# A graph kernel: nodes normalised ahead of the projection loop, stores of the preparation moved into it, last products spread to four positions from the end

### What is the reference?

```python
def _mlp2(h, W1, b1, W2, b2):
    return relu(relu(h @ W1 + b1) @ W2 + b2)

h = maximum(_layernorm(x), 0.0)
row, col = src, dst
edge_in = concatenate([h[col], edge_attr], axis=1)            # 128 wide
out_mask = (row < col)[:, None]
in_mask = (row > col)[:, None]
flow_out = segment_sum(_mlp2(edge_in, Wo1, bo1, Wo2, bo2) * out_mask, row)
flow_in = segment_sum(_mlp2(edge_in, Wi1, bi1, Wi2, bi2) * in_mask, row)
flow = concatenate([flow_in, flow_out], axis=1)               # 128 wide
x = x + _mlp2(flow, Wn1, bn1, Wn2, bn2)
```

### Which lines change?

All nodes are normalised in place in `x_sb` ahead of the loop, by 14 passes of GpSimd that wait for nothing but the reciprocals; the two-step buffer `normed` and GpSimd's subtraction of the ids are gone. The keys are made from comparisons of the ids instead, on VectorE, with the passes interleaved with `rest_of` in another order. The stores of the order keys, bases, biases and row keys are issued inside the loop of projection stores. The loop of the columns begins at step 7 instead of 6. In the plan, the order of the groups is written with a running `due`, and the units of the last batch are spread up to 4 positions from the end instead of 16.

```diff
@@ -45,6 +45,7 @@
 BEHIND = 10
 FIN = 6
 HOT = 16
+LAST = 4
 SAMES = 5
 BOTHS = 3
 MASKEDS = 3
@@ -93,11 +94,13 @@
         self.order = []
         scattered = iter(range(SORTED, sh.groups))
         ends = []
+        due = 1.0
         for n in range(SORTED):
-            self.order.append((False, next(scattered)))
+            while len(self.order) < int(due):
+                self.order.append((False, next(scattered)))
             ends.append(len(self.order))
             self.order.append((True, n))
-            self.order += [(False, next(scattered)) for _ in range(SPACING[n // PER_BATCH] - 2)]
+            due += SPACING[n // PER_BATCH]
         self.order += [(False, g) for g in scattered]
         self.length = len(self.order)
         self.is_sorted = [s for s, _ in self.order]
@@ -162,7 +165,7 @@
             starts = [(h, min(h + CHUNK, sh.node_blocks), 0) for h in range(from_dst, sh.node_blocks, CHUNK)]
             starts += [(h, min(h + CHUNK, to_dst + 1), 1) for h in range(0, to_dst + 1, CHUNK)]
             begin = ends[(batch + 1) * PER_BATCH - 1] + 7
-            end = ends[(batch + 2) * PER_BATCH - 1] + 7 if batch + 1 < BATCHES else self.length - 16
+            end = ends[(batch + 2) * PER_BATCH - 1] + 7 if batch + 1 < BATCHES else self.length - LAST
             mine = []
             for h0, h1, kind in sorted(starts):
                 tiles = [b for b in range(BINS) if self.low[b] < h1 * P and self.high[b] > h0 * P]
@@ -363,7 +366,6 @@
         out_r = sb("out_r", [P, NB, GROUP])
         src_r = src_i[:].bitcast(F32)
         key_r = src_r
-        apart = out_r[:].bitcast(I32)
         rows_u = dst_i[:].bitcast(U16).rearrange("q b (k e) -> q b k e", k=2)
         dmin = sb("dmin", [P, NB])
         dmax = sb("dmax", [P, NB])
@@ -390,7 +392,6 @@
 
         squares = (slot_r[:].rearrange("q b e -> q (b e)")[:, 0:J // 2 * FEAT].rearrange("p (j f) -> p j f", f=FEAT),
                    squares1)
-        normed = sb("normed", [P, 2, STEP, FEAT])
         hT = sb("hT", [P, 2, STEP, P])
         proj_parts = sb("proj_parts", [P, RING3, 2 * STEP, PARTS, HID], BF16)
         proj_rest = sums[:, 0:56, :].rearrange("p j f -> p (j f)").rearrange("p (r m h) -> p r m h", r=2, h=HID)
@@ -424,7 +425,6 @@
         proj_rest_made = sem("proj_rest_made")
         second_made = sem("second_made")
         third_made = sem("third_made")
-        subtracted = sem("subtracted")
         out_copied = sem("out_copied")
         proj_stored = [sem(f"proj_stored{r}") for r in range(RING3)]
         base_made = sem("base_made")
@@ -447,7 +447,7 @@
 
         N_WEIGHTS = 12
         N_CONST = 9
-        COLS_FROM = 6
+        COLS_FROM = 7
         zeros = keep["zeros"]
 
 
@@ -487,21 +487,22 @@
                              proj_parts[:, s % RING3, :, :, :].rearrange("p m k h -> p (m k h)")
                              ).then_inc(proj_stored[s % RING3], 16)
                 clear_tables(sp, keep["zeros"], pieces, tables_zeroed, EARLY + s, EARLY + s + 1)
-            with nc.allow_non_contiguous_dma(reason="one base a group, once"):
-                sp.wait_ge(base_made, 1)
-                sp.dma_start(bases.rearrange("b q -> q b"), base_i[:]).then_inc(bases_out, 16)
-
-            sp.wait_ge(rows_made, 1)
-            sp.dma_start(row_keys.rearrange("(b q) k -> q b k", q=P),
-                         rows_u.rearrange("q b k e -> q b (k e)")).then_inc(rows_stored, 16)
-            sp.wait_ge(order_made, SB)
-            sp.dma_start(order_keys.rearrange("(b q) e -> q b e", q=P), order_r).then_inc(order_stored, 16)
-            sp.wait_ge(bases_out, 16)
-            sp.dma_start(keep["base_row"][:], bases.rearrange("(a b) q -> a (b q)", a=1)).then_inc(bases_in, 16)
-
-            sp.wait_ge(biases_split, 3)
-            for k in range(3):
-                sp.dma_start(keep["bias3"][k:k + 1, :], b_parts[:, k, :]).then_inc(biases_in, 16)
+                if s == COLS_FROM + 1:
+                    sp.wait_ge(order_made, SB)
+                    sp.dma_start(order_keys.rearrange("(b q) e -> q b e", q=P), order_r).then_inc(order_stored, 16)
+                    with nc.allow_non_contiguous_dma(reason="one base a group, once"):
+                        sp.wait_ge(base_made, 1)
+                        sp.dma_start(bases.rearrange("b q -> q b"), base_i[:]).then_inc(bases_out, 16)
+                    sp.wait_ge(biases_split, 3)
+                    for k in range(3):
+                        sp.dma_start(keep["bias3"][k:k + 1, :], b_parts[:, k, :]).then_inc(biases_in, 16)
+                if s == COLS_FROM + 3:
+                    sp.wait_ge(bases_out, 16)
+                    sp.dma_start(keep["base_row"][:], bases.rearrange("(a b) q -> a (b q)", a=1)).then_inc(bases_in, 16)
+                if s == steps - 2:
+                    sp.wait_ge(rows_made, 1)
+                    sp.dma_start(row_keys.rearrange("(b q) k -> q b k", q=P),
+                                 rows_u.rearrange("q b k e -> q b (k e)")).then_inc(rows_stored, 16)
             clear_tables(sp, keep["zeros"], pieces, tables_zeroed, EARLY + steps, len(pieces))
             sp.wait_ge(key_copied, NB)
             sp.dma_start(key_cols, key_col[:].rearrange("p g t -> p (g t)")).then_inc(key_stored, 16)
@@ -537,17 +538,12 @@
                                pattern=[[1, P]], channel_multiplier=-1).then_inc(const_made, 1)
             pool.memset(zeros[:], 0.0).then_inc(zero_made, 1)
 
-            pool.wait_ge(src_in, 16 * 5)
-            pool.wait_ge(dst_in, 16 * 5)
-            pool.tensor_tensor(apart, src_i[:], dst_i[:], ALU.subtract).then_inc(subtracted, 1)
             pool.wait_ge(rstd_made, 1)
 
             def norm(s):
                 if (s + 1) * STEP > J // 2:
                     pool.wait_ge(rstd_made, 2)
-                if s >= 2:
-                    pool.wait_ge(hT_tr, s - 1)
-                pool.tensor_tensor(normed[:, s % 2, :, :], x_sb[:, nodes_of(s), :],
+                pool.tensor_tensor(x_sb[:, nodes_of(s), :], x_sb[:, nodes_of(s), :],
                                    rstd[:, nodes_of(s)].unsqueeze(2).to_broadcast([P, STEP, FEAT]),
                                    ALU.mult).then_inc(normed_made, 1)
 
@@ -555,11 +551,9 @@
                 pool.wait_ge(second_made, s + 1)
                 pool.tensor_tensor(proj_parts[:, s % RING3, :, 2, :], proj_rest[:, s % 2, :, :],
                                    proj_parts[:, s % RING3, :, 1, :], ALU.subtract).then_inc(third_made, 1)
-            for s in range(2):
+            for s in range(steps):
                 norm(s)
             for s in range(steps):
-                if s + 2 < steps:
-                    norm(s + 2)
                 third(s)
 
         @block.scalar
@@ -640,6 +634,7 @@
                 if 0 <= s - COLS_FROM < NB:
                     key_column(s - COLS_FROM)
             second_part(steps - 1)
+            out_column(NB - 1)
 
 
         @block.vector
@@ -679,8 +674,8 @@
             dve.wait_ge(x_in[1], 16 * 2)
             link(nc.vector.tensor_reduce(total[:, second], x_sb[:, second, :], AX_X, ALU.add))
             sum_squares(0, first)
+            invert(0, first)
             centre(1, second)
-            invert(0, first)
             sum_squares(1, second)
 
 
@@ -735,30 +730,32 @@
                 link(nc.vector.tensor_tensor(b_rest[:], b_rest[:], b_parts[:, 1, :], ALU.subtract))
                 nc.vector.tensor_copy(b_parts[:, 2, :], b_rest[:]).then_inc(biases_split, 1)
 
-            dve.wait_ge(subtracted, 1)
-            link(nc.vector.tensor_scalar(slot_r[:], apart, 0.0, float(sh.padded - 1), ALU.is_equal, ALU.mult))
+            dve.wait_ge(src_in, 16 * 5)
+            dve.wait_ge(dst_in, 16 * 5)
             dve.wait_ge(var_made, 2)
             rest_of(0)
             invert(1, second)
+            link(nc.vector.tensor_tensor(out_r[:], src_i[:], dst_i[:], ALU.is_equal))
+            rest_of(1)
             dve.wait_ge(const_made, N_CONST)
-            link(nc.vector.tensor_tensor(src_r, src_i[:], slot_r[:], ALU.max))
-            link(nc.vector.tensor_scalar(out_r[:], apart, 0.0, None, ALU.is_lt))
+            link(nc.vector.scalar_tensor_tensor(src_r, out_r[:], float(sh.padded - 1), src_i[:], ALU.mult, ALU.max))
+            rest_of(2)
+            link(nc.vector.tensor_tensor(out_r[:], src_r, dst_i[:], ALU.is_lt))
             for b in range(SB):
                 nc.vector.scalar_tensor_tensor(order_r[:, b, :].rearrange("q (t p) -> q p t", t=TILES),
                                                src_r[:, b, :].rearrange("q (p t) -> q p t", t=TILES), float(GROUP),
                                                count[:].rearrange("q (t p) -> q p t", t=TILES),
                                                ALU.mult, ALU.add).then_inc(order_made, 1)
             link(nc.vector.tensor_scalar(place[:], place[:], 0.5, None, ALU.subtract))
-            rest_of(1)
+            rest_of(3)
```

(30 more changed lines are left out.)

### Where does the old version spend its time?

The page is one execution under the profiler, slowest core; times in us unless marked ns, Lnnn a source line. Parts: engine busy times, 40 slices in busy tenths (PEclk is TensorE's granted clock), DMA queues, the critical chain, the costliest instruction groups (busy, mean ns, idle before and its releaser), DMA issues. The chain is left out here.

```text
span 5029.1 us, 118209 instructions
## 1 busy us (share of the span) xinstructions
PE 4521.4 (90%) x34838; PEld 3557.9 (71%) x34838; DVE 3896.8 (77%) x15641; ACT 2524.1 (50%) x5352; POOL 3922.1 (78%) x2414
## 2 busy tenths in 40 slices
PE   3499889999999999999999999999999999999955
PEld 3366667777777777777777777777777777778833
DVE  6366568888788888888888888888888778899934
ACT  3377655555555555555555555555555555521122
POOL 4288888888888888888888888888888888885572
PEclk8699999999999999999999999999999999999977
DMA  6577676666666666666666676666666666653376
GB/s 231 176 149 139 122 132 113 113 114 118 108 123 114 111 117 112 106 125 114 111 115 113 108 126 115 112 113 119 106 131 112 109 112 111 106 95 65 53 137 191
DMA packets 941197, 602.99 MB, mean 120 GB/s; under 512 B 698607, under 2 KB 823796, under 8 KB 938235
## 3 DMA queue, kind: packets, MB, share of 16 engines
q1 hardware_dynamic: 481688, 470.46, 32.3%
q0 software_dynamic: 340512, 81.19, 26.9%
q10 hardware_dynamic: 118374, 43.74, 3.5%
HBM read 430.12 MB, written 164.93 MB: 118 GB/s over the span
## 5 line engine op out<-in xcount | busy, mean ns | idle before, releaser
L1368 POOL DMA_INDIRECT flow<-flow_sb,slot_u x2360 | 3830.4, 1623 | 854.9 <-issue 653.7
L1194 PE MATMUL ps_s<-tile_sb,hot 128*128 128x193 bf16 x13790 | 1411.2, 249 | 172.7 <-DVE hot L1076 157.2
L1194 PEld LDWEIGHTS ps_s<-tile_sb,hot 128*128 128x128 bf16 x13790 | 1185.1, 100 | 324.3 <-DVE hot L1076 289.6
L1076 DVE TENSOR_SCALAR hot<-count,offset 128x512 bf16<-128x512 uint16 x4128 | 1312.5, 378 | 6.3 <-PE ps_s L1194 0.4
L1240 PE MATMUL ps_z<-w_second,hidden 128*128 128x128 f32 x6256 | 928.6, 293 | 0.0
L1240 PEld LDWEIGHTS ps_z<-w_second,hidden 128*128 128x128 f32 x6256 | 777.2, 195 | 181.3 <-issue 181.3
L1310 ACT ACTIVATE hidden<-ps_h 128x512 f32<-128x512 f32 x782 | 466.2, 596 | 777.6 <-PE ps_h L1253 777.1
L1250 PE MATMUL ps_h<-maskedT,w_edge 128*128 128x512 f32 x1564 | 828.8, 612 | 0.0
L1262 PEld LDWEIGHTS ps_f<-both,same 128*128 128x128 f32 x4720 | 625.5, 193 | 235.8 <-issue 190.9
L1285 ACT ACTIVATE maskedT<-ps_t 128x512 f32<-128x512 f32 x782 | 459.0, 587 | 523.7 <-PE ps_t L1227 501.5
L1122 DVE SCALAR_TENSOR_TENSOR same<-keys_sb,col,tri 128x128 f32<-128x128 uint16 x2360 | 687.9, 344 | 0.0
(11 more groups left out here) (133 smaller groups left out, 3639.3 us busy)
## 6 DMA issues: line engine op xcount, KB each, us to landing
keys_sb<-row_keys SPq DMA_DIRECT2D x590, 256.0 KB
edges_sb<-in_edge_attr SPq DMA_DIRECT2D x782, 128.0 KB
order_sb<-order_keys SPq DMA_DIRECT2D x192, 256.0 KB
flow<-flow_sb,slot_u POOLq DMA_INDIRECT x2360
stash<-in_order ACTq DMA_DIRECT2D x192, 196.0 KB
tile_sb<-stash SPq DMA_DIRECT2D x96, 392.0 KB, 3.9
window<-proj SPq DMA_DIRECT2D x782, 31.5 KB
keys_sb<-row_keys SPq DMA_DIRECT2D x192, 128.0 KB
```

The costliest lines, as they stand in the source:

```text
L1076: nc.vector.tensor_scalar(hot[:, u % HOT, 0:unit["width"]], keep["count"][:, 0:unit["width"]], offset[:, c % 2, at:at + 1], None, ALU.is_e ...
L1194: last = nc.tensor.matmul(ps_s[:, q % 3, side * SPAN:(side + 1) * SPAN], hot[:, u % HOT, b * P:(b + 1) * P], tile_sb[:, unit["lot"] % FIN, ...
L1368: pool.indirect_dma_start(out=tables[c], out_offset=bass.IndirectOffsetOnAxis(ap=slot_u[:, k % FLOWS, t:t + 1], axis=0), in_=flow_sb[:, k ...
```

### How fast was the old version?

| | |
|---|---|
| median of 3 runs | 5029.06 us (5028.99 to 5034.23) |
| the profiled execution, own time | 5030.84 us |
| its span in the trace | 5029.1 us |
| mean granted TensorE clock | 0.962 |
| busy, TensorE / VectorE / ScalarE / GpSimd | 90% / 77% / 50% / 78% |

### What was predicted before the run?

The prediction took rounds through GpSimd, TensorE and ScalarE to pace preparation, and VectorE, then GpSimd's scatters, to bound the end. 5029 - 45 (12 start, 18 steps, 15 stores) - 75 = 4909, taken as 4912 us; range 4870 to 4955.

### Did it help?

New time over old: 0.9731, so faster.

The changed kernel takes 4896.89 us (median of 4 runs, 4883.15 to 4902.82), the kernel before 5029.02 us (4 runs, 5028.49 to 5034.23): a ratio of 0.9731, 95% interval 0.971 to 0.9752. The forecast was 4912 us with a range of 4870 to 4955. The profiled execution took 4902.82 us, with a span of 4901.1 us, 128.0 us less than the span before.

A forecast was written before the change was run, and what follows sets the result against it.

The forecast's parts named there:

- The start of the preparation: Preparation: without GpSimd's subtraction and with in-place normalisation, TensorE's first transpose starts right behind the first reciprocal, about 12 us earlier.
- the way to slower: Fourteen normalisations ahead delay every store, the loop wins nothing, later sums expose their way: 5045 us; chance of slower 0.02.
- The stores: Between last projection store and first load of the edges: moving stores inside the loop saves 15 of 23.8 us.
- The steps: Preparation loop: every step is one round through GpSimd, TensorE and ScalarE; normalising the nodes ahead saves 18 us.
- The tail: End of edge phase: twelve more positions cost VectorE some 30 us, but the end moves from near 4934 to 4860, 75 less.
- The sums' way becomes the last wait: End of edge phase: writing the sums to memory and reading them back, not the scatters, ends last, near 4860 us.
- VectorE's passes over the keys stay about as long: Preparation, VectorE: the passes over the keys were to take about as long as before.
- The rule that the positions stay the same: Plan: the new order rule gives the same positions, since the spacings are whole numbers; only the last batch of products moves.

### Why was the prediction right in its sum and wrong in three steps?

The main cause of the measured 132 us (128.0 us between the two profiled executions): the preparation reaches the edge phase 65.2 us earlier (168.3 instead of 233.5 us), and GpSimd's scatters end sooner behind the last sorted group, which brings 57 us; some 5 us more lie in the edge phase between the two, which varies by as much from trace to trace. With the new preparation alone the kernel took 4963.03 us where the kernel before took 5023.23 (60 us less), with the last products alone moved 4966.35 us (57 us less); both together give 0.9731 of the time before, and the product of the two ratios is 0.9759.

**The start of the preparation, 12 us forecast: nearly right for TensorE's start, but the whole change gave it back at the first store.** GpSimd's subtraction of the ids held back the first normalisation; without it, and with the first reciprocals begun 2.5 us sooner (25.96 instead of 28.46 us), TensorE's first transposes start at 30.6 instead of 40.3 us, 9.7 us earlier. The first projection store is issued at 59.5 us all the same, and was at 59.4 before: GpSimd runs all fourteen normalisations ahead of its first third part (the last of the three bf16 parts of a step), which starts at 55.9 us, before at 53.6. With the normalisation put back into the loop, and all else as changed, it starts at 42.6 us. So the way to slower that the prediction named, normalisations that delay the stores, is real for the first stores; the later ones more than make it up. No run undoes the earlier start alone.

**The stores, 15 us forecast: right in kind, a little high.** The gap between the last projection store and the first load of the edges shrank from 23.8 to 13.3 us. With the stores of keys, bases and biases put back behind the loop it was 24.8 us, and the edge phase began 12.0 us later.

**The steps, 18 us forecast: wrong, 45.0 us measured, and for the lack of a cause.** The prediction said that every step was one round through GpSimd, TensorE and ScalarE, with the normalisation queued behind the third part. That held in the early steps: from 82 to 108 us the third parts of the kernel before stand 8 to 9 us apart. From the step on in which the columns begin, they stood 14.1 us apart on the average (117.6 to 188.2 us, five steps), and TensorE's long wait was another one: 39.1 us in six waits for VectorE's slot columns (the slots of the edges, which TensorE transposes and VectorE copies out of PSUM). VectorE took these up only behind the residual and the rows of the step; TensorE could transpose the next slots only when the columns were out of PSUM, and its next projection stood behind that in its own order. So each step ran through VectorE's whole list. The change moves the slot columns ahead of the residual. Put back alone, with the nodes still normalised ahead, they make a step 13.8 us long instead of some 6.2 and the edge phase 31.4 us later. The normalisation put back into the loop alone makes it 17.0 us later, near the 18 us that the prediction gave its one cause; what failed is that it took this cause for the pace of every step and gave the move of the slot columns no term. With the stores put back (12.0 us) and the earlier start of TensorE (9.7 us) these come to 70 us, a little over the 65.2 measured, so some of these parts cover each other.

**The tail, 75 us forecast: right in its mechanism, too large, about 57 us measured.** Twelve more positions (groups of 512 edges) beside the products take their scatters with them while VectorE bounds the stretch (342.5 of 350 us busy after the change; TensorE, with 334.9, is not far behind). Behind the last product the kernel before had 76 scatter DMAs left, over 162 us; after the change there are 30 left, over 70 us. In return the stretch of the products grew by 35.6 us (36.5 us when it was the only change), where the prediction had some 30 us from VectorE's busy time; its own figures, 14.48 us in five positions, give 34.8 us for twelve. The rest of the shortfall lies behind the products, where the prediction allowed 58 us to the end of the sums' way and the scatters took 69.1 us. At the 1.86 us from one undelayed scatter to the next, the 28 steps from 4736.3 us to the last one make 52 us; of the other 17 us GpSimd spent 15.5 waiting for earlier scatters to land.

**"The sums' way becomes the last wait": wrong.** The sums' load was issued at 4777.3 us and landed in 10.6 us, near 4788; GpSimd issued scatters until 4805.1 us, and the node phase began 12.0 us behind the last of them (11.9 before). Scatters still end the phase. With the last products alone moved it was the same: sums landed near 4863 us, last scatter at 4878.7.

**"VectorE's passes over the keys stay about as long": nearly.** The eight passes add up to 30.7 us before and 35.2 us after, some of it beside GpSimd's third parts.

The two large errors, 27 us too little for the steps and 18 us too much for the tail, lay on opposite sides; that the time came out 15 us from the forecast, although two of its terms were further off, is in part luck.

**The rule that the positions stay the same** held: with whole spacings the running sum gives the same list of 782 positions as the old loop, and both traces have the same 192 sorted groups and 4128 one-hot matrices.

### What carries over to other kernels?

Where each engine keeps one fixed order, read the waits of every stage by itself before naming its pace: here the early steps waited for GpSimd and the late ones, 39.1 us of them, for two short VectorE instructions that stood at the wrong place of its list. An instruction that another engine needs for its next step belongs ahead of those that nothing waits for. When an engine trails behind the others at the end, count its instructions behind the last of theirs: spreading the dense work over twelve more positions here moved 46 of 76 trailing scatters beside it, at a price of 36 us for the dense stretch. Work done ahead of a loop also stands ahead of the loop's first output: fourteen normalisations ahead held the first third part back by 13 us (55.9 against 42.6 us), which the later steps won back and 17.0 us more.

### What did the runs show of the hardware that was not expected?

GpSimd's third part took 3.58 us in quiet steps and up to 6.70 us beside a VectorE instruction with two inputs in SBUF. The timeline of the kernel after has both cases in neighbouring steps:

```profile
80.22 5.05 DVE L754 SCALAR_TENSOR_TENSOR src_i<-dst_i,out_r 128x3584 f32<-128x3584 int32 x1
...
82.10 6.60 POOL L552 TENSOR_TENSOR proj_parts<-sums,proj_parts 128x1792 bf16<-128x1792 f32 x1 [0.59 <-ACT proj_parts L606]
...
87.31 3.87 DVE L756 TENSOR_REDUCE dmin<-dst_i 128x7 f32<-128x3584 int32 x1
...
89.19 3.58 POOL L552 TENSOR_TENSOR proj_parts<-sums,proj_parts 128x1792 bf16<-128x1792 f32 x1 [0.49 <-ACT proj_parts L606]
```

The first third part begins at 82.10 us, and VectorE's pass ends at 85.27; the 3.17 us between them and 3.58 us make 6.75, near the 6.60 that it took, as if it did its work only behind the pass. The second, beside a reduction, is not lengthened. The Trainium skill, page "SBUF — State Buffer", section "Who interferes with whom", states that a VectorE instruction with two inputs in SBUF contends with a GpSimd instruction that reads SBUF, calls the port pair that the two share an exclusive lock, and states that on trn2 a `tensor_reduce` never contends; both rows agree with it.

The delay goes the other way too. In the kernel after, a pass of VectorE for the columns of the order (L713, two inputs in SBUF) began at 124.99 us, while a third part ran until 128.37, and took 4.21 us; in the kernel before the same pass, with GpSimd idle, took 0.96 us (L718, at 168.81 us). The 3.38 us between and 0.96 us make 4.34, near the 4.21. It lies in the step of the 8.0 us wait, the slowest that is left in the column loop (15.2 us).

Scatters landed later while the sums moved: from 4750 to 4775 us, with the store of the sums under way, the DMA share is 0.95, and up to the landing of their load near 4788 us GpSimd waited as long as 5.55 us for a scatter, where from 4790 to 4805 us 0.30 us lay between two of them. In the kernel before the longest such wait, 8.16 us, also ended when the sums' load landed, near 4861 us. But after the change one wait of 4.11 us ended at 4751.2 us, ahead of the store of the sums (4755.2 us), so their traffic is not shown to be the only cause.
